# Candidates kept in SBUF and multiplied during the recurrence, in a two-layer recurrent kernel

**Profile.** One profiled execution on the slowest core, in us unless ns is written; L12 is line 12 of the kernel. 1 busy time (PEld: TensorE's weight loads), 2 busy tenths in 40 slices (PEclk: granted clock), 3 DMA queues, 4 the chain that ended last, 5 costly groups with the idle time before them and its releaser, 6 DMA issues.

```text
span 192.1 us, 3142 instructions
## 1 busy us (share of the span) xinstructions
PE 180.7 (94%) x1178; PEld 161.7 (84%) x1178; DVE 132.7 (69%) x295; ACT 114.3 (60%) x235; POOL 24.4 (13%) x28
## 2 busy tenths in 40 slices
PE   6769999999999899999799999999999999999990
PEld 6668888888888688886798989899999999999980
DVE  0123578999999999999999969999994550130121
ACT  3225997997898796644133264656556555654450
POOL 1000000200100011231011210222201222220100
PEclk9969999999999999999999999999999999999999
DMA  5994213490050050999003035625374473537426
GB/s 110 245 253 115 64 51 107 109 203 20 0 111 0 0 109 3 177 178 190 0 5 55 2 53 87 135 35 130 59 137 87 64 154 54 125 44 140 82 44 174
DMA packets 12910, 17.83 MB, mean 93 GB/s; under 512 B 2080, under 2 KB 10720, under 8 KB 12896
## 3 DMA queue, kind: packets, MB, share of 16 engines
q0 software_dynamic: 4960, 7.87, 24.8%
q1 hardware_dynamic: 6848, 9.77, 19.9%
q10 hardware_dynamic: 1088, 0.00, 0.3%
HBM read 5.57 MB, written 4.19 MB: 51 GB/s over the span
## 4 chain that ended last, share of the span: by engine, by line
PE 48%; DVE 25%; issue 5%; ACT 2%; DVEq 0%
PE ps L949 31%; PE ps L920 9%; DVE suf L448 7%; PE ps L928 4%; DVE r_d L418 4%; DVE q_s L422 3%; PE ps L958 3%; DVE den L412 3%; DVE q_s L433 2%; DVE q_s L460 2%; DVE x_lo L398 1%; DVE q_s L487 1%; PE ps L967 1%; DVE q_s L469 1%; ACT x_hi L319 1%
## 5 line engine op out<-in xcount | busy, mean ns | idle before, releaser
L949 PE MATMUL ps<-h_t,wh_f 128*128 128x128 f32 x504 | 69.1, 278 | 0.8 <-ACT h_t L315 0.4
L949 PEld LDWEIGHTS ps<-h_t,wh_f 128*128 128x128 f32 x504 | 62.2, 191 | 4.0 <-ACT h_t L315 2.4
L315 ACT ACTIVATE h_t<-ps,bias 128x64 f32<-128x64 f32 x112 | 32.7, 315 | 43.7 <-PE ps L949 39.0
L807 PE MATMUL ps<-x_hi,wt_lo 128*128 128x512 f32 x96 | 38.8, 404 | 0.7 <-issue 0.7
L809 PE MATMUL ps<-x_hi,wt_hi 128*128 128x512 f32 x96 | 37.7, 393 | 0.0
L813 PE MATMUL ps<-x_lo,wt_hi 128*128 128x512 f32 x96 | 29.7, 390 | 0.0
L244 POOL DMA_DIRECT2D den<-h_t x14 | 16.7, 1191 | 74.0 <-ACT h_t L315 74.0
L807 PEld LDWEIGHTS ps<-x_hi,wt_lo 128*128 128x128 f32 x96 | 18.3, 191 | 4.7 <-issue 1.1
L813 PEld LDWEIGHTS ps<-x_lo,wt_hi 128*128 128x128 f32 x96 | 18.1, 189 | 3.9
L809 PEld LDWEIGHTS ps<-x_hi,wt_hi 128*128 128x128 f32 x96 | 18.3, 191 | 3.5
L448 DVE SCALAR_TENSOR_TENSOR suf<-r_d,suf 128x128 f32<-128x128 f32 x64 | 18.5, 289 | 1.9
(11 more groups left out here) (64 smaller groups left out, 238.7 us busy)
## 6 DMA issues: line engine op xcount, KB each, us to landing
x_rows<-in_x SPq DMA_DIRECT2D x16, 256.0 KB, 4.1
x_lo<-x_hi POOLq DMA_DIRECT2D x8, 512.0 KB, 4.6
den<-h_t POOLq DMA_DIRECT2D x14, 256.0 KB, 3.8
out_x<-x_rows SPq DMA_DIRECT2D x14, 256.0 KB, 3.2
out_x<-x_rows SPq DMA_DIRECT2D x2, 192.0 KB, 2.7
h_t<-in_L_cond_W_f SPq DMA_DIRECT2D x1, 256.0 KB, 4.8
h_t<-in_L_cond_W_i SPq DMA_DIRECT2D x1, 256.0 KB, 6.3
h_t<-in_L_cond_W_h SPq DMA_DIRECT2D x1, 256.0 KB, 7.4
```

The source lines that it names most:

```text
L315: nc.scalar.activation(h, z, ACT.Tanh, bias=bias[:, 3, a:a + 1]).then_inc(h_ready, 1)
L807: last = nc.tensor.matmul(to, w_lo[:, dk, rows], x_hi[:, c, dk], start=dk == 0, stop=False, skip_group_check=True)
L949: return nc.tensor.matmul(bank[:, :, cols(t // 2)], wh_f[:, dk, a * P:(a + 1) * P], twice, start=False, stop=dk == 1, skip_group_check=True)
```

**Starting point.**

| what | value |
|---|---|
| time, median of 2 runs | 194.16 us (193.85 to 194.46) |
| the profiled execution, its own time | 193.92 us |
| its span in the profile | 192.1 us |
| mean granted clock of TensorE | 0.991 |
| busy: TensorE matmuls (PE) | 180.7 us, 94% |
| busy: VectorE (DVE) | 132.7 us, 69% |
| busy: ScalarE (ACT) | 114.3 us, 60% |
| busy: GpSimd (POOL) | 24.4 us, 13% |
| recurrence products (L949) on the chain that ended last | 31.0% of the span |

**Computes.**

```python
# layer 0, input x [64, 64, 256], state cond [64, 256]
forget_gate = sigmoid(einsum('bsd,hd->bsh', x, W_f) + b_f)
input_gate  = sigmoid(einsum('bsd,hd->bsh', x, W_i) + b_i)
gate_sum    = forget_gate + input_gate + EPS
forget_norm, input_norm = forget_gate / gate_sum, input_gate / gate_sum
candidate   = einsum('bsd,hd->bsh', x, W_h) + b_h
new_info    = input_norm * candidate
log_cumprod = cumsum(log(forget_norm + EPS), axis=1)
padded      = concatenate([zeros, log_cumprod], axis=1)
scaling     = exp(log_cumprod[:, -1:, :] - padded[:, :-1, :])
hidden      = cumsum(scaling * new_info, axis=1) + exp(log_cumprod) * cond[:, None, :]
x = x + hidden
# layer 1, the same state at its start
xp = einsum('ntd,dh->nth', x, Wx) + b
h_t = tanh(xp_t + h_{t-1} @ Wh)          # for t = 0 .. 63
x = x + h
```

**Patch.** All candidates but that of chunk 0 are moved by ScalarE out of PSUM into SBUF, into tiles that are free by then and a new tile of three chunks (`cands`); VectorE multiplies them there, in the recurrence stage. `PRODUCTS` becomes empty. The suffix products of the last chunk in order go to a half of `h_t`. VectorE's, ScalarE's and TensorE's orders are new; a step of the recurrence has four slots instead of two; of the dummies, those in chunk 0 go, and three single ones are left ahead of the recurrence. The table load that stood ahead of the first tanh is written at ScalarE's start instead. The DMA scratch memory is set to 4,096 bytes.

```diff
+        cands = sb("cands", [P, 3, HALVES, COLS])
-        FILL = 0
+        FILL = 2
...
-        CAND_ORDER = [7, 6, 5, 0, 3, 4, 1, 2]
-        CAND_BANK = [6, 6, 4, 6, 4, 0, 0, 2]
-        PRODUCTS = [7, 6, 5, 3]
-        MOVED_TO = {1: "h 1", 2: "rows 0", 4: "rows 1"}
+        def suffix_of(n):
+            return suf[:, n % SUF] if n < NCH - 1 else h_t[:, 0]
+        CAND_ORDER = [7, 6, 0, 1, 2, 3, 4, 5]
+        CAND_BANK = [6, 6, 6, 4, 0, 2, 4, 0]
+        PRODUCTS = []
+        MOVED_TO = {2: "h 1", 3: "rows 0", 4: "rows 1", 5: "den 3", 6: "cands 1", 7: "cands 0", 1: "cands 2"}
...
-        MOVED_ORDER = [4, 1, 2]
-        MOVED_PRODUCTS = [1, 2, 4]
+        MOVED_ORDER = [7, 6, 1, 2, 3, 4, 5]
+        MOVED_PRODUCTS = [1, 2, 3, 5, 4, 6, 7]
...
-        SECOND_HALF = {6: (0,), 7: (2,), 8: (1,), 9: (3,)}
+        FIRST_HALF = {0: 1, 3: 3}
+        SECOND_HALF = {13: (0,), 15: (2,), 16: (1,), 19: (3,)}
+        WARM_AT = {}
+        STEP_ORDER = (((0, 0), (1, 0), (0, 1), (1, 1)), ((0, 0), (0, 1), (1, 0), (1, 1)))
...
-        PIECES = [[0, 0, 0, 0, 0, 0, 0, 0, 0, 0, 0, 0, 2, 2, 2, 2],
-                  [0, 0, 0, 0, 0, 0, 0, 0, 0, 6, 0, 10, 0, 2, 0, 6],
-                  [0, 0, 0, 0, 0, 5, 0, 5, 0, 0, 0, 5, 0, 3, 2, 4],
-                  [0, 0, 0, 0, 0, 2, 0, 4, 0, 3, 0, 4, 0, 5, 0, 6]]
+        PIECES = [{27: 6, 31: 2},
+                  {23: 4, 25: 3, 27: 3, 31: 14},
+                  {15: 3, 19: 1, 23: 5, 24: 1, 27: 2, 29: 1, 31: 11},
+                  {7: 3, 11: 2, 12: 1, 15: 3, 19: 1, 23: 3, 27: 1, 28: 1, 31: 9},
...
 # ScalarE
+            nc.scalar.preload_act_table_set("sigmoid_and_others")
+            split_x(0)
             split_w(0)
-            split_x(0)
+            split_w(1)
             split_x(1)
-            split_w(1)
-            split_w(2)
-            layer1_weight()
...
             inverses((7,))
-            move_candidate(4)
             move_candidate(1)
             move_candidate(2)
-            nc.scalar.preload_act_table_set("sigmoid_and_others")
+            move_candidate(3)
+            move_candidate(4)
+            move_candidate(5)
...
 # VectorE
             by_suffix(0)
-            product(7)
...
-            by_suffix(2)
...
-            product(6)
...
-            product(5)
...
+            by_suffix(6)
             suffix(7, 1)
             suffix(7, 0)
+            chain(0, 0, 1)
             by_suffix_first(0)
+            decay(0, 1)
             product_first(0)
...
+            decay(0, 5)
+            first_layer(0, 0)
             by_suffix_first(1)
-            by_suffix(6)
+            decay(0, 6)
+            moved_product(1)
             product_first(1)
...
+            by_suffix(2)
...
+            moved_product(6)
+            moved_product(7)
...
 # TensorE
             transpose_x(0)
             transpose_w(0)
             transpose_w(1)
+            gates(0, 0)
             transpose_x(1)
-            gates(0, 0)
-            transpose_w(2)
             gates(0, 1)
...
-                    if slot in (3, 11, 13):
-                        keep_warm(1 - slot // 2 % 2, 2, P, at=D, start=False)
+                    if slot in WARM_AT:
+                        keep_warm(WARM_AT[slot], 2, P, at=D, start=False)
...
-            for done, count in [(suf_steps, T * (NCH - 1) + k) for k in range(1, T + 1)]:
+            for done, count in ((suf_steps, T * NCH), (s_steps, 1), (x1_ready, 1)):
                 pe.wait_ge(done, count)
                 keep_warm(FILL, 1, COLS)
-            for done, count in ((i_inv_ready, NCH - 1), (i_inv_ready, NCH), (w_first_ready, 2), (s_steps, 1),
-                                (s_steps, 3), (x1_ready, 1)):
-                pe.wait_ge(done, count)
-                keep_warm(FILL, 2, COLS)
...
-    nc = bacc.Bacc("TRN2", target_bir_lowering=False, num_devices=1)
+    nc = bacc.Bacc("TRN2", target_bir_lowering=False, num_devices=1, dynamic_dma_scratch_size=4096)
```

More of the change, by code:

```diff
@@ L166, in build, with before @@
         SPLIT_AFTER = [{},
[L167 to L171, removed]
+                       {3: ((2, 0),), 4: ((2, 1),)},
+                       {1: ((3, 0),), 2: ((3, 1),), 7: ((4, 0),)},
+                       {0: ((4, 1),), 6: ((5, 0),), 7: ((5, 1),)},
+                       {6: ((6, 0), (6, 1))},
+                       {4: ((7, 0),)},
                        {0: ((7, 1),)},
                        {}]
-        SECOND_HALF = {6: (0,), 7: (2,), 8: (1,), 9: (3,)}
-        OUT_STEPS = [[], [4, 5], [3, 5], [2, 5]]
-        TRANSPOSES = [[0, 0, 0, 0, 0, 0, 0, 0, 0, 0, 0, 0, 0, 0, 0, 0],
[3 rows of a table removed]
-        PIECES = [[0, 0, 0, 0, 0, 0, 0, 0, 0, 0, 0, 0, 2, 2, 2, 2],
[3 rows of a table removed]
+        FIRST_HALF = {0: 1, 3: 3}
+        SECOND_HALF = {13: (0,), 15: (2,), 16: (1,), 19: (3,)}
+        LAST_AT = {29: 0, 31: 1}
+        WARM_AT = {}
+        OUT_AFTER = [{},
+                     {5: ((0, 0), (0, 1))},
+                     {4: ((1, 0),), 5: ((1, 1),)},
+                     {2: ((2, 0),), 4: ((2, 1),)},
+                     {4: ((3, 0),), 5: ((3, 1),)},
+                     {3: ((4, 0),), 5: ((4, 1),)},
+                     {3: ((5, 0),), 5: ((5, 1),)},
+                     {3: ((6, 0),), 4: ((6, 1),)}]
+        STEP_ORDER = (((0, 0), (1, 0), (0, 1), (1, 1)), ((0, 0), (0, 1), (1, 0), (1, 1)))
+        TRANSPOSES = [{},
[7 rows of a table added]
+        PIECES = [{27: 6, 31: 2},
[6 rows of a table added]
+                  {}]
+        def before(table, slot):
+            return sum(n for at, n in table.items() if at < slot)
         def x1_count(c, th):
@@ L364, in _ @@
             sigmoids(3)
+            split_w(2)
+            layer1_weight()
             split_x(5)
+            first_state()
             sigmoids(4)
@@ L369, in _ @@
             sigmoids(5)
+            move_candidate(7)
             split_x(7)
@@ L383, in _ @@
                         split_x1(*part)
-                    if t in OUT_STEPS[min(c, 3)]:
-                        out_rows(c - 1, OUT_STEPS[min(c, 3)].index(t))
+                    for part in OUT_AFTER[c].get(t, ()):
+                        out_rows(*part)
             act.wait_ge(o_last_in_psum, 2)
@@ L442, in suffix @@
                     dve.wait_ge(ones_ready, 2)
-                if n >= SUF and k == 0:
+                if SUF <= n < NCH - 1 and k == 0:
                     dve.wait_ge(q_ready, scaled.index(n - SUF) + 1)
+                if n == NCH - 1 and k == 0:
+                    dve.wait_ge(wt_in_psum, 3)
                 if n or k:
                     dve.wait_ge(suf_steps, T * n + k)
-                after = suf[:, n % SUF, :, cols(t + 1)] if t < T - 1 else suf[:, (n - 1) % SUF, :, cols(0)]
-                nc.vector.scalar_tensor_tensor(suf[:, n % SUF, :, cols(t)], r_d[:, c + 1, :, cols(t)], EPS, after,
+                after = suffix_of(n)[:, :, cols(t + 1)] if t < T - 1 else \
+                    suf[:, SUF - 1, :, cols(0)] if n == 0 else suffix_of(n - 1)[:, :, cols(0)]
+                nc.vector.scalar_tensor_tensor(suffix_of(n)[:, :, cols(t)], r_d[:, c + 1, :, cols(t)], EPS, after,
                                                ALU.add, ALU.mult).then_inc(suf_steps, 1)
@@ L494, in prefix @@
                     return
+                if c == 0 and t in (1, T // 2):
+                    dve.wait_ge(w_first_ready, 4 if t >= T // 2 else 2)
                 if c or t > 1:
@@ L568, in out_sum_first @@
                 for n in range(NCH):
-                    if n % SUF == c % 2:
-                        dve.wait_ge(q_ready, scaled.index(n if n < NCH - 1 else (n, 1)) + 1)
+                    if n % SUF == c % 2 and n < NCH - 1:
+                        dve.wait_ge(q_ready, scaled.index(n) + 1)
                 to = suf[:, c % 2].rearrange("p a (k j b) -> p j a k b", j=2, k=T // 2)[:, 0]
@@ L593, in chain @@
                 for t in range(start, stop):
-                    if c == 0 and t in (1, T // 2):
-                        dve.wait_ge(w_first_ready, 4 if t >= T // 2 else 2)
                     decay(c, t)
@@ L604, in _ @@
             chunk_split(2)
+            i_by_den(0)
             ratio(0)
+            denominator(1)
             suffix(0, 7)
-            weight_split(2)
             suffix(0, 6)
             suffix(0, 5)
+            chunk_split(3)
             suffix(0, 4)
             suffix(0, 3)
+            denominator(2)
             suffix(0, 2)
@@ L614, in _ @@
             suffix(0, 0)
[L615 to L619, removed]
+            by_suffix(0)
             chunk_split(4)
-            by_suffix(0)
-            product(7)
             ratio(1)
@@ L631, in _ @@
             suffix(1, 2)
+            i_by_den(1)
             suffix(1, 1)
             suffix(1, 0)
+            weight_split(2)
             chunk_split(5)
+            layer1_weight_rest()
             denominator(3)
+            denominator(4)
+            chunk_split(6)
+            i_by_den(2)
             suffix(2, 7)
-            by_suffix(1)
```

(262 more changed lines are left out.)

10 lines of the change are left out of this document (5 added, 5 removed), and 13 rows, old and new, of tables (PIECES, TRANSPOSES).

**After the run.** Faster: a run takes 2.8% less time than it did.

The kernel after takes 187.71 us (median of 11 runs, 187.25 to 187.84) against 193.12 us (10 runs, 191.95 to 194.46): a ratio of 0.9717, 95% interval 0.9685 to 0.975. Executions of the kernel before fall into two groups, near 192.1 and near 193.9 us; the one profiled (193.92 us) is of the upper group, so against the lower group the gain is some 4.4 us and against the upper 6.2. The profiled execution of the kernel after took 188.33 us. Its span is 5.6 us shorter than that of before.

What follows compares the result with a forecast made beforehand. TensorE and VectorE together were taken to bound the kernel up to 93 us, then TensorE alone. The terms 5.4 + 1.2 - 1.3 = 5.3 us, off 194.2, gave 188.9 us, 8 times in 10 between 185.5 and 192.0.

Steps and rivals of the forecast that it cites:

- 5.4 us of an earlier start: Start of the recurrence: claimed to come at about 87.6 us instead of 93.06, 5.4 us earlier.
- TensorE's work before the start stays the same, so it becomes the limit: Before the recurrence: TensorE's last candidate ends near 86.6 us, ScalarE's 0.69 us move frees the bank, start about 87.6.
- TensorE multiplied without a gap: Before the recurrence, kernel before: TensorE claimed to multiply without a gap until its last candidate ends at 86.6 us.
- VectorE had been put at 85 us: Before the recurrence: VectorE claimed to be ready for the start near 85 us.
- 7.2 us were to leave its path: VectorE before the start: products of chunks 7, 6, 5 about 4.2 us; half-chunk work and a by_suffix 3 us more.
- The dummies in chunk 0: Inside chunk 0: removing three pairs of dummies, 0.42 us each, claimed to gain another 1.2 us.
- The table load ahead of the first tanh and the deferred multiplications: First tanh and chunks 0 to 3: load may precede tanh, VectorE's multiplications may hold TensorE; 1.3 us lost together.
- The strongest way to the other side: Chunks 2 to 4: late VectorE inputs give back 5 us, 194 us; within 2%: 0.24, slower by over 2%: 0.04.

**Why the prediction came out, and which of its steps did not.**

The forecast was 188.9 us, from 5.4 us of an earlier start, 1.2 us of dummies and 1.3 us of losses, taken off 194.2 us; 187.71 us was measured, against 193.12 before, so a gain of 5.4 us where 5.3 was forecast. The direction and the place of the gain were right. Three terms were wrong in size and a loss of 1.9 us behind chunk 2 was not in the sum; that these errors nearly cancelled is luck.

- **Main cause.** The recurrence starts 6.47 us earlier (86.59 against 93.06 us), because VectorE, which comes last there in both kernels, has 5.8 us less work ahead of its first layer-one input (64.68 us busy up to that point, against 70.45). Put back alone, two of the three products out of PSUM cost 2.36 us of time, and the multiplications for the second half of chunk 0 with one suffix multiplication of a whole chunk 4.2 us, of which 2.26 us is the later input. With both of these, the old order at TensorE's front and the dummies ahead of the recurrence put back, the first layer-one input came at 92.69 us and the time was 193.34 us, no less than before the change; some 1.3 us of that is from the dummies, and a last chunk shorter by 1.5 us makes up for it. The third product's share was not tried by itself. The 6.47 us are counted from an execution of the kernel before of 193.92 us; against those near 192.1 us the whole gain is 4.4 us.
- **The start was forecast at 87.6 us, set by TensorE; it came at 86.59, set by VectorE.** The step that failed was "TensorE's work before the start stays the same, so it becomes the limit". TensorE was done earlier: the first gate product no longer stands behind the second transpose, which had waited 1.53 us; it came at 10.13 instead of 12.79 us, and the last candidate ended at 84.83 instead of 86.56. The bank's move ended at 85.56, and TensorE then still waited for VectorE until 86.04. (That TensorE multiplied without a gap up to there was a misreading as well: in the kernel before it was busy for 9.29 of the 10 us from 60 to 70; the sum does not use it.) VectorE had been put at 85 us, 1 us too early: by the forecast 7.2 us were to leave its path, and 5.8 left, with two more decay steps of 0.28 us ahead of the input in the new order. With the two lines of TensorE's front swapped back the kernel took 188.54 us, 0.83 more.
- **The dummies in chunk 0, forecast at 1.2 us, were worth 0.2.** Put back after the same steps, they made chunk 0 0.19 us longer, and the kernel took 187.26 us, no more than without them. Their busy time was counted as if all of it lay on the path.
- **The table load ahead of the first tanh and the deferred multiplications, forecast at 1.3 us, cost nothing that shows as a wait.** The load ran from 85.58 to 86.86 us, and the first tanh came at 88.42, after 1.55 us of waiting for TensorE, so the load was not on the path. The Trainium skill ("ScalarE: Activation LUTs", section "What ACT_TABLE_LOAD costs") gives 1283 ns for the load itself; the trace has 1.28 us and agrees. Inside the recurrence TensorE waits for VectorE only once, 0.2 us for the last output, so the seven multiplications found room there; four of them stood there in the kernel before too. A moved one is also shorter: 1.22 us from SBUF, where two halves from PSUM took 1.41.
- **The strongest way to the other side**, late inputs for chunks 2 to 4 that give the gain back, did not come about: the lead grew to 7.49 us at chunk 2 and was 7.37 at chunk 4.
- **What the forecast did not have** is a loss behind chunk 2: 1.9 us of the 7.5 us are given back. 1.16 us are in the last chunk, where three output transposes were set one step earlier and waited 1.35 us for the DMA that adds the output; with those back a step later the chunk took 9.27 instead of 10.28 us and the kernel 186.95 us. One kernel with the early slots had no such wait, so why the DMA's sum comes late stays open. The other 0.73 us are spread over chunks 2 to 6, where TensorE is 10.00 of 10 us busy; what lengthens them was not tried and stays open. So does the larger part of the 1.03 us that chunks 0 and 1 add to the lead, of which the dummies are 0.2.

**What to carry to other kernels.**

When two engines are both full up to a point, look at which one comes last there, and move what the next stage does not need yet from its queue to a stage where it has room; no wait of TensorE shows for VectorE's added multiplications in a stage that TensorE bounds. Count filler (dummy work that keeps an engine busy) at its busy time only where the engine would otherwise have gone on at once: 1.2 us of it was worth 0.2 us here. Keep filler where a late partner would leave the engine idle: with little of it, 2.50 us of idle time were followed by a lower clock and a stretch that took 1.6 us longer. After moving a stage earlier, look again at each fixed slot behind it that consumes a DMA: here one cost 1.35 us of waiting.

**What the runs showed of the hardware that was not expected.**

TensorE's clock fell after short idle times, though not after each of them. With the multiplications for the second half of chunk 0 and one suffix multiplication put back ahead of VectorE's first layer-one input, TensorE stood idle for 2.50 us, followed by a granted clock of 0.88, 0.50 and 0.77 in three windows of 2 us; eight matmuls that took 1.05 us in the kernel after took 1.25 there. In the profiled execution of the kernel before TensorE stood idle for 1.53 us up to 11.20 us, and the windows behind it read:

```profile
10.00:12.00 2.00, 0.80 (x4) 0.83 (x5) 1.05 (x1) 0.00 (x0) 0.00 (x0) 0.75 1.12 292
12.00:14.00 2.00, 2.00 (x9) 1.81 (x8) 0.00 (x0) 0.82 (x1) 0.00 (x0) 0.50 1.06 250
```

0.50 is the lower of the two levels, 1.2 GHz. The kernel after is at 1.00 in both windows. With only the two lines of TensorE's front swapped back, the profiled execution had an idle time as long, and its clock stayed at 1.00:

```profile
10.95 1.09 PE L935 MATMUL ps<-ident,x_rows 128*128 128x128 f32 x8 [1.81 <-DMA x_rows<-in_x]
```

```profile
10.00:12.00 2.00, 1.05 (x9) 1.06 (x10) 1.07 (x2) 0.00 (x0) 0.00 (x0) 1.00 1.13 303
12.00:14.00 2.00, 2.00 (x11) 1.60 (x10) 0.86 (x1) 1.49 (x2) 0.00 (x0) 1.00 1.11 267
```

The Trainium skill ("TensorE: Matmul & The Clock Gate", section "What's actually happening") says that the gate is set by how busy the array has been recently. The windows of the kernel before agree with it; the last two show that the length of one idle time does not tell by itself whether the clock falls.

This also bears on the two groups of times of the kernel before. Of its executions that were timed beside the experiments, the eleven at 191.8 to 192.5 us have a mean granted clock of 0.993 or more, the thirteen at 193.6 to 194.3 us one of 0.984 to 0.991. With the two front lines swapped back, three runs of 188.5 us have 0.994 or more and one of 190.30 us 0.991; all twelve of the kernel after have 0.993 or more and lie between 187.25 and 188.33 us. So the groups go with the clock, and the lower clock turns up with the old order at TensorE's front; a part of the gain over the median of the kernel before is that its upper group has no counterpart after the change. No profile of its lower group was taken, so it is not shown that the windows above are what parts the two.
